# First attention with plain 32-bit projections instead of three-part split products

### What does this kernel compute?

```python
a = _layer_norm(audio_kv, ln_gamma, ln_beta)
Q = (hidden_states @ Wq.T).reshape(B, Tt, HEADS, HEAD_DIM).transpose(0, 2, 1, 3)
K = (a @ Wk.T).reshape(B, Ta, HEADS, HEAD_DIM).transpose(0, 2, 1, 3)
V = (a @ Wv.T).reshape(B, Ta, HEADS, HEAD_DIM).transpose(0, 2, 1, 3)
scores = jnp.einsum('bhtd,bhsd->bhts', Q, K) * scale
...
attn = jax.nn.softmax(scores, axis=-1)
out = jnp.einsum('bhts,bhsd->bhtd', attn, V)
out = out.transpose(0, 2, 1, 3).reshape(B, Tt, D)
out = out @ Wo.T
return hidden_states + jnp.tanh(gate) * out
```

### Which lines change?

All four projections of the first attention, for both batches, are single 32-bit matmuls of the weights as fetched and of the inputs as they are. The splits of the weights, of x, of the normalized context and of the attention's output are left out; Q and K are still split as they leave PSUM, for the scores, and the factor of Q that was in its weights is now applied there. The fetched weights land in another place. The residual x is loaded later, the mask and the statistics and normalization of the second batch move from slots 10 and 14 to 18 and 19.

```diff
-                self.raws = [self.late[:, i * KC * D:(i + 1) * KC * D].rearrange("p (c n) -> p c n", c=KC) for i in range(len(at))]
+                self.raws = [raw_place(KC + i) if first else self.late[:, i * KC * D:(i + 1) * KC * D].rearrange("p (c n) -> p c n", c=KC)
+                             for i in range(len(at))]
...
-                SPLIT_AT = {1: 2, 9: 3} if first else {1: 1}
+                HIGH_AT, LOW_AT = ({}, {}) if first else ({1: 1}, {1: 1})
...
-                        for b in range(B):
-                            SP.dma_start(X[b][:, :, :], tokens(d["x"], b)).then_inc(*x_in[b].inc())
...
+                        if first and c < B:
+                            SP.dma_start(X[c][:, :, :], tokens(d["x"], c)).then_inc(*x_in[c].inc())
...
+                    def plain_T(to, w, src, c2, c):
+
+                        m = 2 * c2 + c
+                        for k in range(KC):
+                            ins = PE.matmul(to[c2][:, c * T:(c + 1) * T], w[:, k, m * P:(m + 1) * P], src[:, k, :],
+                                            start=k == 0, stop=k == KC - 1)
+                        return ins
+
+                    def plain_N(bank, xT, w, t, ks):
+
+                        for k in ks:
+                            ins = PE.matmul(bank[:, :], xT[:, k, t * P:(t + 1) * P], w[:, k, :], start=k == 0, stop=k == KC - 1)
+                        return ins
+
+                    def plain_front(f, s):
+
+                        if s in (0, 2):
+                            c2 = s // 2
+                            if s == 0:
+                                PE.wait_ge(*start.ld_oth[f % 2](f // 2 + 1))
+                                if f == 0:
+                                    PE.wait_ge(*split.fetched[0](1))
+                            if f:
+                                PE.wait_ge(*ev_v(2 * f - 1 + c2))
+                            plain_T(fb, start.raws[0], start.other[f % 2], c2, 0)
...
+                        elif s in (4, 6):
+                            c2 = s // 2 - 2
+                            if c2 == 0:
+                                PE.wait_ge(*nrm(NT * (f + 1)))
+                            if f:
+                                PE.wait_ge(*loO(2 * f + 1 + c2))
+                            xpose(raw, (fb if f else sb)[c2], c2).then_inc(*xposed.inc())
+                        elif s in (9, 11):
+                            c2 = s // 2 - 4
+                            if c2 == 0:
+                                PE.wait_ge(*ev_x(2 * f + 2))
+                                if f == 0:
+                                    PE.wait_ge(*split.fetched[1](1))
+                            PE.wait_ge(*loO(2 * f + 1 + c2))
+                            plain_T(fb, start.raws[1], aT, c2, 0)
...
-                                PE.wait_ge(*lo_t(2 * o + 2))
+                                PE.wait_ge(*(normed if first else lo_t)(2 * o + 2))
...
+                            if first:
+                                plain_N(fb[t], oT, start.raws[3], t, range(0, 2))
...
-                            evict(dO[f % 2][0], fb[c2], c2, None, hiO)
+                            ACTE.activation(chunk2(dO[f % 2][0], c2), as2(fb[c2]), ACT.Copy, scale=-scale).then_inc(*hiO.inc())
...
-                        if s == 10:
+                        if s == (18 if first else 10):
                             start.stats(p)
-                        elif s == 14:
+                        elif s == (19 if first else 14):
                             if p and not first:
                                 DVE.wait_ge(*xposed(2 * p))
                             start.apply(p)
...
-                    first_front.high_other(0)
-                    first_front.low_other(0)
-                    first_front.split.high(0)
-                    first_front.split.low(0)
...
-                    first_front.split.high(1)
-                    first_front.split.low(1)
```

More of the change, by code:

```diff
@@ L339, in low_keys @@
                     DVE.tensor_tensor(chunk2(self.made.keys_lo[p], c2), chunk2(self.made.keys[p], c2), chunk2(hi, c2).bitcast(F32),
[L340 to L350, removed]
                                       ALU.subtract).then_inc(*self.lo_o.inc())
@@ L454, in sp_program @@
                                 if p >= 2:
-                                    SP.wait_ge(*start.lo_o(2 * (p - 1)))
+                                    SP.wait_ge(*mmO(2 * (p - 1)))
                             masked(p)
@@ L534, in half_T @@
                                         for k in range(KC)])
-                    def front(f, s):
-                        if first and s in (0, 2):
+                    def plain_T(to, w, src, c2, c):
[10 more added lines that the diff above has]
+                        if s in (0, 2):
                             c2 = s // 2
                             if s == 0:
-                                PE.wait_ge(*lo_o(2 * f + 2))
+                                PE.wait_ge(*start.ld_oth[f % 2](f // 2 + 1))
                                 if f == 0:
-                                    PE.wait_ge(*wlo(1))
+                                    PE.wait_ge(*split.fetched[0](1))
                             if f:
                                 PE.wait_ge(*ev_v(2 * f - 1 + c2))
[L546 to L549, removed]
+                            plain_T(fb, start.raws[0], start.other[f % 2], c2, 0)
+                        elif s in (1, 3):
+                            plain_T(fb, start.raws[0], start.other[f % 2], s // 2, 1).then_inc(*mmO.inc())
                         elif s in (4, 6):
@@ L553, in front @@
                                 PE.wait_ge(*nrm(NT * (f + 1)))
-                            if first:
+                            if f:
                                 PE.wait_ge(*loO(2 * f + 1 + c2))
-                            elif f:
+                            xpose(raw, (fb if f else sb)[c2], c2).then_inc(*xposed.inc())
[7 more added lines that the diff above has]
+                            plain_T(fb, start.raws[1], aT, c2, 0)
+                        elif s in (10, 12):
+                            plain_T(fb, start.raws[1], aT, s // 2 - 5, 1).then_inc(*mmA.inc())
+                        elif s in (13, 15):
+                            t = s // 2 - 6
+                            PE.wait_ge(*loA(2 * f + 1 + t))
+                            if f == 0 and t == 0:
+                                PE.wait_ge(*split.fetched[2](1))
+                            plain_N(fb[t], aT, start.raws[2], t, range(0, 2))
+                        elif s in (14, 16):
+                            t = s // 2 - 7
+                            plain_N(fb[t], aT, start.raws[2], t, range(2, KC)).then_inc(*mmV.inc())
+                    def front(f, s):
+                        if first:
+                            plain_front(f, s)
+                        elif s in (4, 6):
[3 more added lines that the diff above has]
+                            if f:
                                 PE.wait_ge(*loA(2 * f - 1 + c2))
@@ L563, in front @@
                                 if f == 0:
-                                    PE.wait_ge(*wlo(2 if first else 1))
+                                    PE.wait_ge(*wlo(1))
                                 for k in range(KC):
@@ L575, in front @@
                             half_T(wA, aTp, c2, 1, fb[c2]).then_inc(*mmA.inc())
[L576 to L584, removed]
                     def out_part(o, s):
@@ L591, in out_part @@
                             if t == 0:
-                                PE.wait_ge(*lo_t(2 * o + 2))
+                                PE.wait_ge(*(normed if first else lo_t)(2 * o + 2))
                                 PE.wait_ge(*(ev_v if first else loA)(2 * B if o + 2 >= B else 2 * (o + 2)))
                                 if o == 0:
-                                    PE.wait_ge(*wlo(out_split))
+                                    PE.wait_ge(*(split.fetched[3](1) if first else wlo(out_split)))
                             if o:
@@ L599, in out_part @@
                                 ahead.last_bank(t)
-                            proj_N(fb[t], wo, oTp, t, 0, 2, last=False)
+                            if first:
+                                plain_N(fb[t], oT, start.raws[3], t, range(0, 2))
+                            else:
+                                proj_N(fb[t], wo, oTp, t, 0, 2, last=False)
                         elif s in (5, 7):
                             t = s // 2 - 2
-                            proj_N(fb[t], wo, oTp, t, 2, 2, first=False).then_inc(*om.inc())
+                            if first:
+                                plain_N(fb[t], oT, start.raws[3], t, range(2, KC)).then_inc(*om.inc())
+                            else:
+                                proj_N(fb[t], wo, oTp, t, 2, 2, first=False).then_inc(*om.inc())
                     for c in TURNS:
@@ L676, in front @@
                                 k = 2 * c2 + c
```

(35 more changed lines are left out.)

### What does the profiler show before the change?

How to read it: one execution, slowest core, us unless ns; L and a number is a source line. 1 busy time by engine, 2 the same in 40 slices (tenths; PEclk the granted TensorE clock), 3 DMA queues, 4 the chain that set the end, 5 groups by cost and what they waited for, 6 DMA issues and landing times. The chain is left out here.

```text
span 696.3 us, 9181 instructions; the slowest of 8 cores (675.0 to 696.3 us)
## 1 busy us (share of the span) xinstructions
PE 588.3 (84%) x3481; PEld 464.3 (67%) x3481; DVE 380.7 (55%) x747; ACT 273.2 (39%) x610; POOL 182.2 (26%) x103
## 2 busy tenths in 40 slices
PE   1598989968968996999989985996588789988997
PEld 1586767747946683667656674884566557966996
DVE  3566555432355369998786765474655553146111
ACT  3437576423220221021023273351485666457221
POOL 1000036002000114875455413643100054421000
PEclk9799989999997898868877866798769698999999
DMA  7700070006502453448678400300003700040000
GB/s 204 213 13 3 0 243 0 1 3 174 180 1 62 108 126 73 128 133 154 153 162 218 141 0 3 119 1 0 19 1 97 267 1 1 1 131 6 32 1 31
DMA packets 32052, 55.78 MB, mean 80 GB/s; under 512 B 5812, under 2 KB 11560, under 8 KB 32008
## 3 DMA queue, kind: packets, MB, share of 16 engines
q1 hardware_dynamic: 30856, 54.14, 28.2%
q10 hardware_dynamic: 1152, 1.05, 0.6%
HBM read 53.09 MB, written 2.10 MB: 79 GB/s over the span
## 5 line engine op out<-in xcount | busy, mean ns | idle before, releaser
L1088 POOL TENSOR_TENSOR weights_raw<-C_S,C_rT 128x1024 f32<-128x1024 f32 x31 | 66.4, 2141 | 54.4 <-DVE C_K L1552 53.5
L248 POOL TENSOR_TENSOR weights_lo<-weights_raw,weights_lo 128x2048 fp32r<-128x2048 f32 x6 | 27.5, 4584 | 125.5 <-ACT weights_lo L242 125.5
L1158 PE MATMUL vbank<-E_kv_raw,weights_raw 128*128 128x256 f32 x192 | 54.6, 450 | 0.8 <-DVE E_kv_raw L1474 0.8
L1158 PEld LDWEIGHTS vbank<-E_kv_raw,weights_raw 128*128 128x128 f32 x192 | 43.2, 229 | 12.8 <-issue 5.4
L1542 DVE TENSOR_TENSOR weights_raw<-weights_raw,vbank 128x1024 f32<-128x1024 f32 x32 | 38.8, 1214 | 10.1 <-DMA weights_raw<-act_vT 9.8
L633 ACT ACTIVATE A_late_raw<-A_late_raw,A_smin 128x256 f32<-128x256 f32 x64 | 31.9, 501 | 28.9 <-DVE A_smin L737 28.8
L633 ACT ACTIVATE E_late_raw<-E_late_raw,E_smin 128x256 f32<-128x256 f32 x64 | 31.9, 501 | 22.5 <-DVE E_smin L737 22.4
L173 PE MATMUL bank<-A_sides_lo,weights_lo 128*128 128x256 f32 (+1 forms) x216 | 35.8, 322 | 4.6 <-DVE weights_lo L254 3.5
L737 DVE CUSTOM_DVE_ANT_0 E_late_raw<-vbank,E_late_raw 128x256 f32<-128x256 f32 x64 | 24.2, 419 | 27.9 <-PE vbank L483 27.9
L1562 DVE TENSOR_TENSOR_SCAN C_S<-bank,C_K 128x512 f32<-128x512 f32 x32 | 38.8, 1213 | 1.2 <-ACT bank L1347 1.0
L737 DVE CUSTOM_DVE_ANT_0 A_late_raw<-vbank,A_late_raw 128x256 f32<-128x256 f32 x64 | 24.3, 419 | 26.3 <-PE vbank L483 26.3
(11 more groups left out here) (371 smaller groups left out, 1466.0 us busy)
## 6 DMA issues: line engine op xcount, KB each, us to landing
weights_raw<-act_vT SPq DMA_DIRECT2D x32, 512.0 KB
weights_raw<-in_L_xattn_fc_w SPq DMA_DIRECT2D x3, 1024.0 KB, 9.2
E_late_raw<-in_L_xattn_proj_w SPq DMA_DIRECT2D x2, 1024.0 KB, 9.7
Z_raw<-in_xT SPq DMA_DIRECT2D x2, 512.0 KB, 5.5
A_late_raw<-in_L_WqT SPq DMA_DIRECT2D x1, 1024.0 KB, 8.7
A_raw<-in_ctx SPq DMA_DIRECT2D x2, 512.0 KB, 6.7
A_late_raw<-in_L_WkT SPq DMA_DIRECT2D x1, 1024.0 KB, 12.0
A_late_raw<-in_L_WvT SPq DMA_DIRECT2D x1, 1024.0 KB, 15.7
```

The source lines that it names most:

```text
L248: POOL.tensor_tensor(self.pairs[i][1], self.raws[i], self.pairs[i][0].bitcast(F32), ALU.subtract).then_inc(*self.lo.inc())
L1088: engine.tensor_tensor(Vk[N % NV][:, :, :].rearrange("p j (t e) -> p j t e", e=2), Sx[N % NX][:, :, :, None].broadcast_to([P, JQ, TP, 2]), ...
L1158: ins = PE.matmul(bank[:, c * T:(c + 1) * T], w[:, k, m * P:(m + 1) * P], xT[:, k, :], start=k == 0, stop=k == KC - 1)
```

### How long did it take before?

| | before |
|---|---|
| median of 3 runs | 693.2 us (689.84 to 695.7) |
| profiled execution | 698.01 us |
| its span on the slowest core (core 6) | 696.3 us |
| spans of the 8 cores | 675.0 to 696.3 us |
| mean granted TensorE clock, core 6 | 0.867 |
| busy PE / PEld | 588.3 us (84%) / 464.3 us (67%) |
| busy DVE / ACT / POOL | 380.7 / 273.2 / 182.2 us |

### What happened to the run time?

Faster: a run takes 1.1% less time than it did.

The kernel after takes 685.0 us (median of 4 runs, 682.96 to 686.4) beside 693.29 us (689.84 to 695.7): a ratio of 0.9887, 95% interval 0.984 to 0.9935. In a second series on another chip the ratio was 0.9881 (0.9819 to 0.9943). It is faster, by 8 us and not by the 26 that were forecast. (In some runs one die was granted a markedly lower clock than the other; those are left out of what follows.)

The account below looks back on a forecast made before the run. It took turn 0 as bound by landings and splits, later turns mostly by TensorE. Gains of 13.5 + 6 + 2.5 + 5 = 27 us, less 1 for the clock, gave 667 us, range 658 to 678.

Parts of the forecast that it names:

- the 26 that were forecast: Whole kernel: gains by turn sum to 27 us, less 1 for a clock granted less; predicted 667 us.
- The price of a plain product: All projections: a plain 32-bit matmul of 256 columns costs 0.22 us against 0.41 for three split ones; 0.44 for 512.
- the forecast's parts: First attention: 13.5 us in turn 0, 6 in turn 1, 2.5 in turn 2, 5 in turn 3, sum 27.
- Turn 1: forecast 6 us shorter: Turn 1: cheaper products save about 8.5 us of a nearly full TensorE; heads' chain through DVE and ACT leaves 6.
- 2.5 us of gain: Turn 2: the output projection saves 2.5 to 3 us; 2.5 enters the sum.
- Turn 0: forecast 13.5 us: Turn 0: transposes 9 us earlier, K and V 3.5 us each instead of 7.3 and 5.8, no splits between; gain 13.5 us.
- 31 for the scores: End of turn 0: scores, at 44.4 us before, could begin at about 30; 31 taken for queueing and statistics.
- The statistics ahead of the softmax: End of turn 0: second context queues behind Wo, its statistics precede the softmax on DVE; scores taken at 31, not about 30.
- Turn 3: forecast 5 us: Turn 3: output split's 2.3 us wait goes and matmuls fall from 7.4 to 3.5 us; about 5 gained.
- The forecast's way to a slower kernel: Dense stages behind: clock falls from 0.867 to 0.83, costing about 26 us, giving 697 us; slower by over 1%: 0.01.

### Why was the prediction wrong?

The first attention runs in turns. Turn 0 projects the first batch alone, turn 1 projects the second and has the first one's heads, turn 2 has the second one's heads and the first output projection, turn 3 the last output projection. A slot is a quarter of one such projection.

**The main cause.** The change gained 8.3 us (693.29 to 685.0) because it takes the splits off ACT and DVE, and no more because it makes each projection dearer on TensorE. A kernel with three fp32r passes for each product, as before, but of a stand-in operand and with nothing split for them, started the next layer at 143.6 us in the mean of the cores. Before it was 156.1, and after 150.7 and 151.8 in two traces. So the splits that are gone, with the loads and statistics that were moved, were worth about 12.5 us of the first attention, 10.1 of them in turn 0 up to the first scores, and the plain product cost 7 to 8 of that. With the splits of the four weights alone put back into the kernel after, the next layer started at 154.5 us.

**The price of a plain product: the step that failed.** The forecast took 0.22 us for a plain 32-bit matmul of 256 columns, from a group of 32 in the time mix that takes 7.07 us. But the trace records such a matmul twice: the first attention's Q has 16 matmuls in the program and 32 records in the trace.

```profile
L530 PE MATMUL bank<-Z_raw,weights_raw x64: 379/379/796, 14.2 to 50.9; 128*128 128x256 f32 x64
L530 PE MATMUL bank<-A_sides_raw,weights_raw x64: 379/379/483, 26.3 to 73.1; 128*128 128x256 f32 x64
```

These are the records of Q and of K for both batches in the kernel after, 64 each for 32 matmuls each. The 16 of K in turn 0 took 7.17 us, about 0.44 a product, twice what was taken. In turn 1 four products take 1.73 us from their start to the next group's, 0.43 each, where the four threefold ones that they replace took 1.49, 0.37 each. The Trainium skill, page "FP8 and Floating Point Precision", section "TensorE Precision Notes", says that a true FP32 product is four passes through the array. Taking a pass as one column a cycle at 2.4 GHz, four passes of 256 columns would be 4 x 256 / 2.4 = 427 ns, an estimate that the 0.43 us of the trace agrees with.

At the forecast's price the forecast would have held, in part by luck. With half of each contraction left out, which brings a product to 0.22 us, the next layer started at 128.8 us in the mean of the six cores whose clock stayed high, 27.3 us earlier than before, and the forecast's parts add up to 27. But they are other parts: 17.3 us up to the first scores where 13.5 were forecast, 1.8 in turn 1 where 6 were, and 8.3 in turns 2 and 3 where 7.5 were.

**Turn 1: forecast 6 us shorter, in fact longer.** The heads' turn took 43.9 us before on the profiled core (44.35 to 88.25) and 46.8 after (40.30 to 87.13): 12 slots at 0.24 us are the 2.9. The turn is bound by TensorE, so the sign followed the price. Turn 2 likewise became longer, from 55.2 to 55.9 us up to the last values on the profiled cores, where 2.5 us of gain were forecast.

**Turn 0: forecast 13.5 us, measured 6 at the first scores and 3 at the first softmax.** That ACT stood behind the landing and splitting of Wv before it could evict Q was read rightly: with only that split moved, in the kernel before, the transposes of the context began at 22.0 us instead of 26.9. The end of the turn was not: K and V took 7.2 and 7.0 us instead of 3.5 each. Q did not start at 10 us either, since TensorE first waits for the last small constant, which landed at 13.40 on the profiled core (11.0 to 13.8 on the eight), and its 32 records then took 9.63 us where K's took 7.17. With half of each contraction left out the first scores stood at 27.8 us in the mean and the softmax at 32.7, where the forecast had 31 for the scores. In that run turn 1 came out 5.1 us shorter than in the kernel after on one core (46.8 to 41.7), 2.2 shorter than before, where 6 had been forecast: TensorE waited 2.1 us for the second batch's x, and 8 records behind that wait took 3.68 us at a lower clock instead of about 1.9. So turn 0 was read rightly but for the price, and turn 1 would have fallen short even at the forecast price, by a wait and a clock that the sum had at nothing.

**The statistics ahead of the softmax.** The forecast took 1 us for them. They delay the softmax by 3.1 us and cost nothing: put earlier, they left the start of the next layer at 150.6 us, beside 150.7. TensorE has other work meanwhile.

**Turn 3: forecast 5 us, measured 1.7** (from the last values to the next layer 11.9 us before, 10.2 after). The forecast named 2.3 us of wait and 3.9 of matmuls, which make 6.2, and took 5. The wait for the output's split fell from 2.27 to 0.88 us. The projection went from 7.40 to 7.13 us and not to 3.5, and it did not become longer only because the clock there was granted at 0.84 before and 1.00 after. The same 24 fp32r matmuls took 5.77 us for V in turn 0 of the kernel before:

```profile
38.65 5.77 PE L173 MATMUL bank<-weights_lo,A_sides_lo 128*128 128x512 f32 x24
```

These are the windows of the last projection, before and after (us, busy PE, PEld, DVE, ACT, POOL, then the clock):

```profile
144.00:155.00 11.00, 7.92 (x36) 5.63 (x28) 3.48 (x5) 1.30 (x3) 0.00 (x0) 0.84 0.00 0
```

```profile
143.50:153.00 9.50, 7.77 (x28) 3.09 (x20) 2.19 (x3) 0.27 (x1) 0.00 (x0) 1.00 0.00 0
```

**The clock.** The forecast's way to a slower kernel was a lower granted clock in the dense stages behind. It did not come. The mean grant rose, from 0.886 to 0.915 in the profiled executions. It is not the cause of the gain either: with the weight splits put back and the products plain, it was still 0.911, and the ratio was 0.9971 where the kernel after has 0.9887 and 0.9881.

**What stays open.** The mean span of the eight cores became about 6 us shorter, and 4.3 to 5.5 of them are made in the first attention; whether the rest comes from the clock of later stages was not tried. How the 12.5 us divide among the splits of the weights, of x, of the context and of the output was tried for the weights alone. Nor does any run say why Q's first records in turn 0 are slow, but their pace doubled while the DMA engines stayed as busy, which speaks against their traffic (last section).

### What carries over to other kernels?

Before a price is taken from a group of records, count the instructions of the program behind it: here 32 records were 16 matmuls, and that turned a gain on TensorE into a loss. A three-pass split product (0.37 us at 256 columns) is cheaper on TensorE than a plain 32-bit one (0.43), so plain products paid only where the splits stand in the way, as in the first turn without heads (5.9 us shorter up to the scores), and cost where TensorE is the bound (2.8 us in the next turn). The best of both was the 12.5 us of the run that had three passes and no splits, which shows what could be gained at most and is no kernel, as its products are of a stand-in. Splits taken from the engines' critical order, not fewer passes, are what this stage was short of.

### What did the runs show that I had not expected?

- With half of the contraction left out the cores fell apart: cores 6 and 7 were granted 0.81 in the heads' turn and 0.78 behind it, cores 0, 1 and 4 were granted 1.00 and 0.97. Core 6 ended at 671.5 us and core 0 at 657.6, and the metric is the slowest. In the same kernel's run of 666.03 us cores 6 and 7 had mean clocks of 0.908 and 0.903, so it is not the kernel alone that does it. Windows of core 6, then of core 0 (window, us, busy PE, PEld, DVE, ACT, POOL, granted clock, DMA share, GB/s):

```profile
42.00:75.00 33.00, 30.57 (x226) 20.04 (x228) 18.52 (x67) 20.75 (x64) 0.00 (x0) 0.81 0.00 1
75.00:133.00 58.00, 54.61 (x332) 39.59 (x324) 26.87 (x88) 33.70 (x86) 18.24 (x4) 0.78 0.23 73
```

```profile
42.00:75.00 33.00, 27.18 (x241) 17.50 (x240) 20.46 (x77) 22.44 (x73) 0.00 (x0) 1.00 0.14 39
75.00:133.00 58.00, 51.36 (x326) 35.60 (x327) 28.01 (x80) 32.41 (x81) 18.23 (x4) 0.97 0.18 61
```

- In turn 0 of the kernel after the granted clock is 1.00 while Q's 32 records take 9.63 us and K's 32 take 7.17 at the same grant. A row of the granted clock at 1.00 does not by itself mean full pace (core 4, columns as above):

```profile
17.20:18.20 1.00, 1.00 (x4) 0.73 (x4) 0.55 (x2) 0.00 (x0) 0.42 (x1) 1.00 0.85 299
18.20:19.20 1.00, 1.00 (x4) 0.82 (x3) 0.46 (x2) 0.00 (x0) 0.00 (x0) 1.00 0.97 348
19.20:20.20 1.00, 1.00 (x7) 0.87 (x6) 0.00 (x0) 0.00 (x0) 0.00 (x0) 1.00 1.04 406
20.20:21.20 1.00, 1.00 (x6) 0.90 (x5) 0.03 (x1) 0.60 (x1) 0.00 (x0) 1.00 0.92 344
```

In the two windows up to 19.2 us there are 4 records each, in the two behind them 7 and 6, and the grant is 1.00 in all four. The longest of Q's records took 796 ns, where the median is 379. The DMA engines are as busy behind the change of pace (1.04 and 0.92) as ahead of it (0.85 and 0.97), which speaks against their traffic as the reason. Ahead of Q, TensorE had done a single short operation, at 13.40 us.
